# A layer of convolved attention and a mixture of experts on one core: the experts without loops, and the second part of the down product at 128 rows

### Which function is being tuned?

```python
x = x + xattn(ctx, ctx, layernorm(x))       # (16, 128, 256), long convolution of k*v, times q
xf = layernorm(x).reshape(2048, 256)
scores = softmax(xf @ gate_w.T)             # 64 experts
gate_vals, idx = top_k(scores, 6)
# every expert takes the tokens that chose it, at most 128; an empty place is token 2048, a row of zeros
h  = silu(einsum('ecd,eid->eci', xe, w1)) * einsum('ecd,eid->eci', xe, w3)    # 176 wide
ye = einsum('eci,edi->ecd', h, w2)
routed = sum over the 6 choices of ye * gate_vals
z = silu(xf @ sw1.T) * (xf @ sw3.T) @ sw2.T # the shared expert
x = x + routed + z
```

### What does the change do?

The loops over blocks 1 to 6 are written out on every engine. Gathers and scatters take their row numbers straight from `slot_token` and not from copies (`src`, `dest`), and the semaphore increments beside the waits (`held`, `pool_held`, `sp_held`) go. `wb_sb` gets 128 lanes and `he` 256 columns, both filled with zeros by VectorE at the start. The second transpose, the second evacuation (now one of 128x256) and the second down product work on 128 rows.

```diff
-        wb_sb = sb("wb_sb", [FR, WR, L])
-        src = sb("src", [P, BLK], I32)
-        dest = sb("dest", [P, BLK], I32)
+        wb_sb = sb("wb_sb", [P, WR, L])
-        he = sb("he", [P, 2, FI])
+        he = sb("he", [P, 2, 2 * P])
...
                 if later(b):
                     sp.wait_ge(w_in[j], 16 * b)
-                    sp.sem_inc(sp_held, 1)
                     sp.wait_ge(wb_in[j], 16 * b)
-                    sp.sem_inc(sp_held, 1)
                 sp.dma_start(w_sb[:, r, :], wa[e, :, :]).then_inc(w_in[j], 16)
-                sp.dma_start(wb_sb[:, r, :], wb[e, :, :]).then_inc(wb_in[j], 16)
+                sp.dma_start(wb_sb[0:FR, r, :], wb[e, :, :]).then_inc(wb_in[j], 16)
+
+            sp.wait_ge(s_wb_zero, 1)
...
-            with sp.Fori(2, E // BLK) as b:
+            for b in range(2, E // BLK):
...
-                pool.wait_ge(src_ready, e + 1)
...
-                pool.sem_inc(pool_held, 1)
                 pool.indirect_dma_start(
                     out=xe[:, s, :], out_offset=None, in_=xf_dram,
-                    in_offset=bass.IndirectOffsetOnAxis(ap=src[:, j:j + 1], axis=0),
+                    in_offset=bass.IndirectOffsetOnAxis(ap=slot_token[:, e:e + 1], axis=0),
...
-                pool.sem_inc(pool_held, 1)
                 pool.indirect_dma_start(
                     out=acc_dram[i],
-                    out_offset=bass.IndirectOffsetOnAxis(ap=dest[:, j:j + 1], axis=0),
+                    out_offset=bass.IndirectOffsetOnAxis(ap=slot_token[:, e:e + 1], axis=0),
...
+            pool.wait_ge(table_step, 5)
             for j in range(FETCH):
                 fetch(0, j)
-            experts(0)
-            with pool.Fori(1, E // BLK - 1) as b:
+            for b in range(E // BLK):
                 experts(b)
-            experts(E // BLK - 1)
...
             dve.tensor_tensor(dtap, anti[:, :].unsqueeze(1).to_broadcast([P, H, P]),
                               dsk[:, :].unsqueeze(2).to_broadcast([P, H, P]), ALU.mult).then_inc(s_dmul, 1)
+            dve.memset(wb_sb[:, :, :], 0.0).then_inc(s_wb_zero, 1)
+            dve.memset(he[:, :, FI:2 * P], 0.0).then_inc(s_he_zero, 1)
             dve.wait_ge(s_dmul, 1)
...
                 if later(e, BLK):
-                    dve.wait_ge(added[j % 2], 16 * (b * (BLK // 2) + j // 2 - BLK // 2 + 1))
                     dve.wait_ge(ye_ready, e - BLK + 1)
-                dve.sem_inc(held, 1)
-                dve.tensor_copy(dest[:, j:j + 1], slot_token[:, bass.ds(e, 1)]).then_inc(dest_ready, 1)
...
-                dve.tensor_tensor(he[:, j % 2, :], ge[:, j % 2, :], HH[j % 2][:, FI:2 * FI], ALU.mult
+                dve.tensor_tensor(he[:, j % 2, 0:FI], ge[:, j % 2, :], HH[j % 2][:, FI:2 * FI], ALU.mult
...
-                    if not (last and j + FETCH >= BLK):
-                        index(*shift(b, j, FETCH))
...
-                act.activation(heT[:, j % 2, 0, :], HT[j % 2][:, 0:P], ACT.Copy)
-                act.activation(heT[0:FR, j % 2, 1, :], HT[j % 2][0:FR, P:2 * P], ACT.Copy).then_inc(heT_ready, 1)
+                act.activation(heT[:, j % 2, :, :].rearrange("p k c -> p (k c)"), HT[j % 2][:, 0:2 * P], ACT.Copy
+                               ).then_inc(heT_ready, 1)
...
-                pe.transpose(HT[j % 2][0:FR, P:2 * P], he[:, j % 2, P:FI], ident[:, :]).then_inc(he_tr, 1)
+                pe.transpose(HT[j % 2][:, P:2 * P], he[:, j % 2, P:2 * P], ident[:, :]).then_inc(he_tr, 1)
...
-                pe.matmul(YE[j % 2][:, 0:L], lhsT=heT[0:FR, j % 2, 1, :], rhs=wb_sb[:, r, :],
+                pe.matmul(YE[j % 2][:, 0:L], lhsT=heT[:, j % 2, 1, :], rhs=wb_sb[:, r, :],
                           start=False, stop=True).then_inc(e_down, 1)
...
+            pe.wait_ge(s_he_zero, 1)
+            pe.wait_ge(s_wb_zero, 1)
+            for b in range(E // BLK):
                 experts(b)
```

More of the change, by code:

```diff
@@ L175, in build @@
         w_in = [sem(f"w_in{i}") for i in range(BLK)]
+        s_wb_zero, s_he_zero = sem("wb_rest_zeroed"), sem("he_rest_zeroed")
         wb_in = [sem(f"wb_in{i}") for i in range(BLK)]
@@ L194, in build @@
         stored = [sem(f"stored{j}") for j in range(GB)]
-        held, pool_held, sp_held = sem("waits_held"), sem("pool_waits_held"), sem("sp_waits_held")
+        held = sem("waits_held")
         onehot_ready, us_ready, zs_ready, th_ready = [sem(n) for n in (
@@ L204, in build @@
             "e_down_done", "ye_ready")]
-        eq_done, gate_ready, src_ready, dest_ready = [sem(n) for n in (
-            "eq_done", "gate_ready", "src_ready", "dest_ready")]
+        eq_done, gate_ready = sem("eq_done"), sem("gate_ready")
         added = [sem(f"added{i}") for i in range(2)]
@@ L760, in gates @@
                 dve.tensor_tensor(eq[:, j % 2, :], xe[:, s, EXP:EXP + TOPK],
-                                  iota_e[:, bass.ds(e, 1)].to_broadcast([P, TOPK]), ALU.is_equal
+                                  iota_e[:, e:e + 1].to_broadcast([P, TOPK]), ALU.is_equal
                                   ).then_inc(eq_done, 1)
@@ L808, in _ @@
             dve.wait_ge(table_step, 5)
-            def index(b, j):
-                dve.tensor_copy(src[:, j:j + 1], slot_token[:, bass.ds(b * BLK + j, 1)]).then_inc(src_ready, 1)
-            dve.tensor_copy(src[:, 0:FETCH], slot_token[:, 0:FETCH]).then_inc(src_ready, FETCH)
             for t in range(LEFT + 2, B):
@@ L818, in _ @@
             hidden(0, 0)
-            experts(0)
-            with dve.Fori(1, E // BLK - 1) as b:
+            for b in range(E // BLK):
                 experts(b)
-            experts(E // BLK - 1)
             gated(E // BLK - 1, BLK - 1)
@@ L1003, in _ @@
             silu(0, 0)
-            experts(0)
-            with act.Fori(1, E // BLK - 1) as b:
+            for b in range(E // BLK):
                 experts(b)
-            experts(E // BLK - 1)
         @block.tensor
@@ L1285, in _ @@
             pe.wait_ge(late_added, B - LEFT)
-            experts(0)
-            with pe.Fori(1, E // BLK - 1) as b:
+            pe.wait_ge(s_he_zero, 1)
+            pe.wait_ge(s_wb_zero, 1)
+            for b in range(E // BLK):
                 experts(b)
-            experts(E // BLK - 1)
             down(E // BLK - 1, BLK - 1)
```

### What did one profiled run look like?

One profiled execution on the slowest core, in us unless ns is written; L12 is line 12 of the kernel. 1 busy time (PEld: TensorE's weight loads), 2 busy tenths in 40 slices (PEclk: granted clock), 3 DMA queues, 4 the chain that ended last, 5 costly groups with the idle time before them and its releaser, 6 DMA issues. The chain is left out here.

```text
span 448.2 us, 8537 instructions
## 1 busy us (share of the span) xinstructions
PE 368.5 (82%) x1872; PEld 258.0 (58%) x1872; DVE 281.9 (63%) x1017; ACT 137.8 (31%) x452; POOL 312.0 (70%) x392
## 2 busy tenths in 40 slices
PE   0869599889979968988999989888999989999200
PEld 0768497778868846667656544454554545655100
DVE  5799988999998999996444334344343343433144
ACT  2143013325423443753333322322323323323000
POOL 7989699499759833133678678878878788887510
PEclk9989979989998999999999999999999999999755
DMA  7999930000000000001599999999999998545589
GB/s 277 391 385 353 336 112 12 15 14 14 12 15 12 15 13 26 26 26 39 131 254 272 256 247 231 242 253 239 235 244 245 245 246 191 84 86 74 59 233 341
DMA packets 42318, 72.86 MB, mean 163 GB/s; under 512 B 4912, under 2 KB 31024, under 8 KB 42160
## 3 DMA queue, kind: packets, MB, share of 16 engines
q1 hardware_dynamic: 30000, 55.21, 36.5%
q0 software_dynamic: 12288, 17.31, 22.4%
HBM read 55.19 MB, written 17.31 MB: 162 GB/s over the span
## 5 line engine op out<-in xcount | busy, mean ns | idle before, releaser
L482 POOL DMA_INDIRECT routed_sum<-prod,dest x64 | 101.5, 1586 | 32.1 <-issue 12.9
L1239 PE MATMUL bank<-w_sb,xn 128*128 (+1 forms) x256 | 92.5, 484 | 0.3 <-ACT xn L974 0.3
L468 POOL DMA_INDIRECT qT<-token_rows,src x64 | 68.0, 1062 | 25.6 <-issue 19.5
L782 DVE TENSOR_SCALAR prod<-bank,gate 128x256 f32<-128x256 f32 x64 | 31.0, 484 | 82.3 <-PE bank L1260 55.7
L372 POOL TENSOR_TENSOR kv<-kT 128x256 f32<-128x256 f32 (+1 forms) x128 | 67.7, 559 | 1.6 <-PE bank L1036 1.6
L1239 PEld LDWEIGHTS bank<-w_sb,xn 128*128 128x128 f32 x256 | 43.4, 189 | 34.5 <-issue 20.2
L982 ACT ACTIVATE ge<-bank 128x176 f32<-128x176 f32 x64 | 20.3, 318 | 122.5 <-PE bank L1239 122.5
L536 DVE TENSOR_TENSOR prod<-bank,qT 128x128 f32<-128x128 f32 (+1 forms) x192 | 51.3, 321 | 3.1 <-PE bank L1036 2.5
L1034 PE MATMUL bank<-kv,T 128*128 128x192 f32 x128 | 36.4, 369 | 16.3 <-DVE prod L536 15.4
L1260 PE MATMUL bank<-wb_sb,xn 48*128 (+1 forms) x128 | 44.5, 428 | 0.0
L773 DVE TENSOR_TENSOR he<-ge,bank 128x176 f32<-128x176 f32 x64 | 21.6, 338 | 36.3 <-ACT ge L982 35.8
(11 more groups left out here) (121 smaller groups left out, 666.8 us busy)
## 6 DMA issues: line engine op xcount, KB each, us to landing
w_sb<-in_wa SPq DMA_DIRECT2D x64, 480.0 KB, 5.2
routed_sum<-blank SPq DMA_DIRECT2D x2, 2176.0 KB, 19.8
wb_sb<-in_wb SPq DMA_DIRECT2D x64, 48.0 KB, 4.9
token_rows<-rows SPq DMA_DIRECT2D x16, 136.0 KB, 1.7
T<-in_taps SPq DMA_DIRECT2D x4, 512.0 KB, 7.8
T<-routed_sum SPq DMA_DIRECT2D x4, 512.0 KB, 5.0
kT<-routed_sum SPq DMA_DIRECT2D x4, 512.0 KB, 5.6
out<-kT SPq DMA_DIRECT2D x4, 512.0 KB, 4.2
```

The costliest lines, as they stand in the source:

```text
L468: pool.indirect_dma_start(out=xe[:, s, :], out_offset=None, in_=xf_dram, in_offset=bass.IndirectOffsetOnAxis(ap=src[:, j:j + 1], axis=0), ...
L482: pool.indirect_dma_start(out=acc_dram[i], out_offset=bass.IndirectOffsetOnAxis(ap=dest[:, j:j + 1], axis=0), in_=ye[:, j % YE_R, :], in_o ...
L1239: last = pe.matmul(HH[j % 2][:, 0:2 * FI], lhsT=xeT[:, j % 2, k, :], rhs=w_sb[:, r, k * 2 * FI:(k + 1) * 2 * FI], start=k == 0, stop=k == 1)
```

### What were the times without the change?

| what | value |
|---|---|
| median of 3 runs | 451.11 us (450.63 to 451.48) |
| profiled execution, its own time | 449.98 us |
| its span | 448.2 us |
| TensorE busy | 368.5 us (82%) |
| weight loads busy | 258.0 us (58%) |
| VectorE busy | 281.9 us (63%) |
| ScalarE busy | 137.8 us (31%) |
| GpSimd busy | 312.0 us (70%) |
| DMA, share of 16 engines: hardware queue, software queue | 36.5%, 22.4% |
| L482 scatters, 64 | 101.5 us busy, 1586 ns each |
| L468 gathers, 64 | 68.0 us busy, 1062 ns each |

### Faster or slower?

The kernel needs nearly the same time, 0.47% more.

Over 20 runs of each, the change takes 453.27 us (448.11 to 457.63) and the kernel before 450.35 us (448.09 to 451.81). The ratio is 1.0047, with a 95% interval of 1.0027 to 1.0066: slower by about 2.1 us. A ratio leaves out executions more than 1.5% above the fastest of the same kernel, which the medians and spreads keep, so the two medians, 2.9 us apart, don't divide to exactly 1.0047. The profiled execution took 453.94 us, with a span of 452.2 us.

What follows compares the result with a forecast made beforehand. GpSimd was taken to bound the expert stage at 3.26 us per expert. From 451.1 us, minus 3.3 (bumps), plus 1.7 (fill), minus 0.3 (index) gave 449.2 us, 8 times in 10 between 441.5 and 453.5.

Steps and rivals of the forecast that it cites:

- the bumps: GpSimd's 56 scatter periods: 4.8 us over 56 times 3.26; written-out blocks and an earlier row index take about 3.3 off.
- The DMA engines aren't the bound: Expert stage: despite a DMA share of 0.96, not the bound, as at 0.52 the pace stays at 3.26 us.
- The period of GpSimd: Expert stage: stays at 3.26 us per expert, as none of the work removed from VectorE, ScalarE and TensorE is on GpSimd.
- the gaps of 0.30 us: GpSimd, after each gather or scatter (0.30 and 0.31 us): not made by the loop, so kept.
- The fill: Zeroing padded weights on VectorE ahead of the additions to T: takes 2 to 4.5 us, 1.7 us counted in the sum.
- The index ready without a copy: Row index for gathers and scatters, needing no copy: gives 0.3 us back.
- The tail: End of the kernel: tied to the scatters' landing, so it stays.
- The way to the other side: Fill takes 4.5 us, nearly all reaching the end; bumps come from late transfers or code: 454.5 us; slower overall had 0.27.

### Why was the prediction wrong?

The forecast was 449.2 us, 1.9 us less than before; measured were 453.27 us beside 450.35, slower by 0.47% (0.27 to 0.66%). 453.27 lies in the range of 441.5 to 453.5 us, but on the other side of no change.

**What failed: the bumps.** The prediction saw that GpSimd's 56 scatter periods took 4.8 us more than 56 times 3.26 us, put them down to the ends of the loops' blocks and to late row indices, and took 3.3 us off. They are neither, and instead of 3.3 us less they came to 3.45 us more (187.43 to 190.88 us). Nearly all of them are scatters that waited for the landing of the scatter two before, which adds to the same sum. In the trace before, a landing takes 3.8 us undisturbed and 5.4 us on average (7.7 at most) beside the transfers of the experts' weights; over about 5.7 us it delays a scatter. With the loads of the weights of experts 16 to 63 left out of the kernel before (they compute with the weights already there), the loops stayed, every bump vanished (56 periods in 182.7 us), and it took 445.43 us beside 449.40. The row that the prediction cited, a scatter at 299.95 us with "DVE src" as its releaser, was read as a late row index; it starts 0.81 us behind the landing of the scatter two before, and the copy only ended near it.

**The main cause of the loss.** The change makes scatters land late beside the weights' transfers more often: 22 of the first 46 took over 5.7 us in its trace, 10 in the trace before. Without the late weights the loss is gone: 443.72 us for the change, 445.43 for the kernel before treated alike. So the loss comes through these transfers; no other cost of the change can be seen.

**Which part of the change does it is open.** Written out, SyncE's queue asks for the next 528 KB of weights 0.03 us after a down product and not 0.51 us after it. With SyncE's loop alone put back into the change, the ratio to the kernel before was 0.9981 (0.9952 to 1.0010), below the 1.0047 (1.0027 to 1.0066) of the change, which speaks for the earlier request as a part of the cause. Two things speak against calling it shown. The profiled execution of that kernel still had 17 late landings and 190.3 us for the 56 periods; and SyncE's queue written out alone in the kernel before gave 1.0010 (0.9980 to 1.0039), little or nothing. Without the padding the written-out kernel lost as much as the change, 1.0045 (1.0010 to 1.0079), so the padding isn't needed for the loss. With the padding alone it was 1.0017 (0.9972 to 1.0062), which leaves open whether it adds to it. Why a request half a microsecond earlier should meet the scatters worse was not looked into.

**"The DMA engines aren't the bound" was half right.** The pace of 3.26 us with a DMA share of 0.52 showed that their throughput didn't set the undisturbed pace. It said nothing on how long one scatter takes to land when the share is 0.96, and there the slack is under 2 us: two periods are 6.5 us, a landing takes 3.8 at best, and the dependent scatter starts 0.8 us after it.

**The period of GpSimd** stayed at 3.26 us with the gaps of 0.30 us, as forecast, though the semaphore increments went. So the work taken from TensorE (23.8 to 20.7 us in 26), VectorE and ScalarE brought nothing in the steady run: it let them wait longer for GpSimd.

**The fill** of the padded weights was put at 2 to 4.5 us, and took 3.47. Of it 1.7 us were to reach the end, and nothing did that can be seen. The first product of the convolution came 1.5 us later (12.78 to 14.27 us), but the 49th of its 384 products at 28.73 us, and 28.80 before. The kernel written out without padding or fill, whose first product came at 12.84 us, lost as much as the change.

**The index ready without a copy** was to give 0.3 us. From the first gather to the first scatter of the expert stage passed 11.80 us and not 12.50; the share of the index in these 0.7 us wasn't isolated. In the six kernels with the experts written out this stretch took 11.75 to 11.95 us, and in the four with the loops 12.37 to 12.56.

**The tail**, said to stay, was 0.8 us longer in the profiled execution. Its 63rd scatter shares the DMA engines with the first reads of the sums, and landed 5.8 us after its start and not 4.9, and the last scatter waits for it; this landing varied between 4.1 and 5.8 us over the traces.

**Luck in the number.** The span was forecast to shrink by 1.9 us and grew by 4.0, which is 5.9 off. The bumps alone missed by 6.75 us (3.3 less, 3.45 more), the tail by 0.8, and the expert stage's first gather came 0.4 us later; the fill, whose 1.7 us didn't come, and the 0.4 us that the first scatter gained beyond the 0.3 took off again. So 453.27 us stayed inside the range partly by terms that missed the other way.

**The way to the other side** that was named had the right mechanism in it, bumps from late transfers that don't go with the loop. It priced only their staying, though, and not their growing, and leaned on a costly fill to reach 454.5 us.

### What carries over to other kernels?

When an engine's rhythm has irregular delays, look for the transfer whose landing each of them follows before giving them to control flow; a releaser that names an engine long done is a sign of it. A transfer on a dependent chain has a landing time that depends on what else is in flight, so the moment of a large prefetch matters: here an added wait that sent the weights' requests out two by two cost 2%, with no other instruction changed. Before speeding up the engines beside the bottleneck, ask which transfers their earlier end will release.

### What did the hardware show besides?

- A scatter with addition of 128 rows of 1 KB lands in 3.8 us from its start with a DMA share of about 0.52, and in 5.4 us on average (up to 7.7) at a share of about 0.95, both in the trace before. The Trainium skill, page "DMA: Bandwidth & Descriptors", section "Queues, rings and completion order", says that each DMA engine takes turns between the queues that have work for it, a packet at a time. The traces agree as far as they go: the scatter comes from GpSimd's queue and the weights from SyncE's, and the scatter slows while both have work.
- A product with 48 rows of weights isn't cheaper than one with 128: 428 ns each before and 379 ns after. Ahead of each load of 48 rows, and again ahead of the next load of 128, the weight loads stood idle for 0.33 us, as here in the trace before:

```profile
242.11 0.29 PEld L1260 LDWEIGHTS bank<-wb_sb,xn 48*128 48x128 f32 x2 [0.33 <-issue]
...
242.73 0.89 PEld L1239 LDWEIGHTS bank<-w_sb,xn 128*128 128x128 f32 x4 [0.33 <-issue]
```

With 128 rows throughout, the idle time before these loads went from 21.2 (L1260) to 3.3 us (L1241) in sum. The Trainium skill, page "TensorEngine Tiling (Array Packing)", section "Key Properties", says that a change of tiling mode drains TensorE, which fits this if a 48-row product counts as such a mode; no run here tests that. The padding saved TensorE about 3 us in 26 (23.25 us busy in the written-out kernel without it, 20.68 with it), in a stage where TensorE wasn't the bound.
- The gap of 0.30 us after each gather or scatter on GpSimd was the same in a loop, written out, with and without a semaphore increment ahead of it, and with one wait or three.
- From a landing to the start of the GpSimd scatter that waits for it passed 0.8 us, to the start of a VectorE instruction 0.13 us.
